# Three edge passes of a two-layer graph network: register loads, id buffers, PSUM operands and the order of work

## What was changed

In the gather pass and the last pass SyncE makes one register load a step, of all entries of the step, where it made two; the table gets a column with the block to store `LATE0` or `LATE1` steps later, and the store stands behind the loads. The gather pass has eight buffers for ids, edge attributes and sources instead of four (four for the gathered rows and the sums as before), and ScalarE takes the sources two steps ahead instead of one. In the scatter pass VectorE reads the ramp, which is copied to PSUM once, and the gathered vectors for the dots from PSUM; the mixed products lie in the bank of the turned products; TensorE begins each step with the second layer of two steps before and ends it with the hot transposes, and ScalarE's copies are put in a like order.

```diff
@@ -19,6 +19,7 @@
...
+LATE0, LATE1 = 6, 6
...
@@ -543,8 +544,9 @@
...
-            nc.vector.memset(ints[:, :, 3], 0).then_inc(ints_ready, 1)
-            dve.wait_ge(ints_ready, 5)
+            nc.vector.memset(ints[:, 0:behind, 3], 0).then_inc(ints_ready, 1)
+            nc.vector.tensor_copy(ints[:, behind:ng, 3], wide[0:1, 3, 0:ng - behind]).then_inc(ints_ready, 1)
...
@@ -1367,7 +1369,7 @@
...
-    U = UNROLL
+    U, SLOTS = LONG_UNROLL, 4
...
@@ -1384,63 +1386,72 @@
...
-            def store(i, u):
-
-                sp.wait_ge(acc_ready, i * 2 + 2)
-                settle(sp, C)
-                found = load_ints(nc, mybir.EngineType.SP, ints[0:1, bass.ds(i * 2, 2), 2], [agg.shape[0] - 1] * 2)
-                for h in range(2):
-                    sp.dma_start(agg[bass.ds(found[h], 1), :, :].rearrange("g p f -> p (g f)"), acc[u][:, h, :],
-                                 cond=found[h] != 0).then_inc(acc_out[u], 16)
+            def store(u, h, to):
+
+                sp.dma_start(agg[bass.ds(to, 1), :, :].rearrange("g p f -> p (g f)"), acc[u][:, h, :], cond=to != 0)\
+                    .then_inc(acc_out[u], 16)
...
                 def step(i, u, k):
-                    if not before(i, 5):
-                        store(i - 5, (u - 5) % U)
-
+                    limits = [rec.shape[0] - G, C["blocks"] * P, agg.shape[0] - 1, agg.shape[0] - 1]
                     if not before(i, U):
                         sp.wait_ge(msg_ready, i - (U - 1))
                         sp.wait_ge(spread_ready, i - (U - 1))
                         settle(sp, C)
-                    found = load_ints(nc, mybir.EngineType.SP, ints[0:1, bass.ds(i * 2, 2), 0], [rec.shape[0] - G] * 2)
+                    found = load_ints(nc, mybir.EngineType.SP, ints[0:1, bass.ds(i * 2, 2), :].rearrange("o g w -> o (g w)"),
+                                      limits * 2)
                     for h in range(2):
-                        at = found[h]
+                        at = found[4 * h]
                         sp.dma_start(ids[u][:, 2 * h:2 * h + 2, :], group_rows(records, at)).then_inc(in_[u], 16)
                         sp.dma_start(eT[u][:, h * G:(h + 1) * G], attributes[:, bass.ds(at, G)]).then_inc(in_[u], 16)
-                loop_pairs(sp, n, step, peel=2, step=U)
+                    if not before(i, LATE0):
+
+                        sp.wait_ge(acc_ready, (i - LATE0) * 2 + 2)
+                        settle(sp, C)
+                        for h in range(2):
+                            store((u - LATE0) % SLOTS, h, found[4 * h + 3])
+                loop_pairs(sp, n, step, peel=1, step=U)
...
@@ -1481,14 +1492,15 @@
...
             def step(i, u, k):
-                if not is_last(i, n):
-                    take_sources(*shifted(i, u, k, 1))
+                if not (isinstance(i, int) and i >= n - 2):
+                    take_sources(*shifted(i, u, k, 2, U))
                 if not before(i, 1):
-                    scale(*shifted(i, u, k, -1))
+                    scale(*shifted(i, u, k, -1, U))
                 hidden(i, u, k)
                 if not before(i, 1):
-                    spread(*shifted(i, u, k, -1))
+                    spread(*shifted(i, u, k, -1, U))
             take_sources(0, 0, 0)
+            take_sources(1, 1, 0)
...
@@ -1626,15 +1639,16 @@
...
-        xps, yps = a.ps("x"), a.ps("y")
+        xps, ramp_ps = a.ps("x"), a.ps("ramp")
+        yps = xps[:, 2 * P:2 * P + TILES * MV]
...
@@ -1680,7 +1696,7 @@
...
-                nc.vector.tensor_tensor(hot[v][:, :, :], bcast(C["node_ramp"][:, :], 1, TILES), bcast(local[v][:, :], 2, P),
+                nc.vector.tensor_tensor(hot[v][:, :, :], bcast(ramp_ps[:, 0:P], 1, TILES), bcast(local[v][:, :], 2, P),
...
@@ -1702,7 +1718,8 @@
...
-                nc.vector.tensor_tensor(dots[:, :, :, :], vectors(v), bcast(ids[u][:, :, R_SH:R_SH + 3], 3, MV), ALU.mult)\
+                gathered = nps[:, :].rearrange("p (j f) -> p j f", j=TILES)[:, :, MS:D].rearrange("p j (c f) -> p j c f", c=3)
+                nc.vector.tensor_tensor(dots[:, :, :, :], gathered, bcast(ids[u][:, :, R_SH:R_SH + 3], 3, MV), ALU.mult)\
...
@@ -1793,30 +1813,32 @@
...
             def step(i, u, k):
                 if not before(i, 1):
                     hidden(*shifted(i, u, k, -1, U))
+                if not before(i, 2):
+                    take_products(*shifted(i, u, k, -2, U))
+                if not before(i, 1):
                     take_near(*shifted(i, u, k, -1, U))
-                if not before(i, 3):
-                    take_mixed(*shifted(i, u, k, -3, U))
+                if not before(i, 2):
+                    take_mixed(*shifted(i, u, k, -2, U))
+                take_features(i, u, k)
                 take_transposed(i, u, k)
-                if not before(i, 2):
-                    take_products(*shifted(i, u, k, -2, U))
                 take_tail(i, u, k)
...
@@ -1854,6 +1878,7 @@
...
+                    pe.wait_ge(dots_ready, i)
...
@@ -1865,7 +1890,7 @@
...
-                    pe.wait_ge(xev, i)
+                    pe.wait_ge(y_out, i)
...
@@ -1896,24 +1918,26 @@
...
             def step(i, u, k):
+                if not before(i, 2):
+                    second_layer(*shifted(i, u, k, -2, U))
                 if not before(i, 1):
                     first_layer(*shifted(i, u, k, -1, U))
-                    pick(*shifted(i, u, k, -1, U))
-                transposes(i, u, k)
                 if not before(i, 2):
                     turn_products(*shifted(i, u, k, -2, U))
                 if not before(i, 1):
-                    second_layer(*shifted(i, u, k, -1, U))
+                    pick(*shifted(i, u, k, -1, U))
                 if not before(i, 2):
                     mix_products(*shifted(i, u, k, -2, U))
+                turn_features(i, u, k)
+                turn_hot(i, u, k)
...
@@ -1965,28 +1989,29 @@
...
+            def store(u, to):
+
                 sp.dma_start(agg[bass.ds(to, 1), :, :].rearrange("g p f -> p (g f)"), acc[u][:, :], cond=to != 0)\
                     .then_inc(acc_out[u], 16)
 
             def step(i, u, k):
-                if not before(i, 6):
-                    store(i - 6, (u - 6) % U)
-
                 if not before(i, U):
                     sp.wait_ge(summed, i - (U - 1))
                     settle(sp, C)
-                first = load_ints(nc, mybir.EngineType.SP, ints[0:1, bass.ds(i, 1), 0], limits[0:1])[0]
-                sp.dma_start(row[u][:, :, 0:ROW_B], group_rows(rows_b, first, G1)).then_inc(in_[u], 16)
+                found = load_ints(nc, mybir.EngineType.SP, ints[0:1, bass.ds(i, 1), :].rearrange("o g w -> o (g w)"), limits)
+                sp.dma_start(row[u][:, :, 0:ROW_B], group_rows(rows_b, found[0], G1)).then_inc(in_[u], 16)
+                if not before(i, LATE1):
+
+                    sp.wait_ge(acc_ready, i - LATE1 + 1)
+                    settle(sp, C)
+                    store((u - LATE1) % U, found[3])
...
```

More of the change, by code:

```diff
@@ L474, in _, with group_table @@
             nc.vector.tensor_tensor(place_i[:, :], place[:, :], padding[:, :], ALU.add).then_inc(stored, 1)
-def group_table(nc, C, stage, count, nb, n_edges, size, ng, meta_dram, table, ints):
+def group_table(nc, C, stage, count, nb, n_edges, size, ng, behind, meta_dram, table, ints):
     cols = -(-ng // P)
@@ L545, in _ @@
             nc.vector.tensor_copy(ints[:, :, 2], wide[0:1, 3, :]).then_inc(ints_ready, 1)
-            nc.vector.memset(ints[:, :, 3], 0).then_inc(ints_ready, 1)
-            dve.wait_ge(ints_ready, 5)
+            nc.vector.memset(ints[:, 0:behind, 3], 0).then_inc(ints_ready, 1)
+            nc.vector.tensor_copy(ints[:, behind:ng, 3], wide[0:1, 3, 0:ng - behind]).then_inc(ints_ready, 1)
+            dve.wait_ge(ints_ready, 6)
         @block.sync
@@ L1377, in edges_gnn0 @@
         src = [a.sb(f"src{i}", [P, TILES], I32) for i in range(U)]
-        gath = [a.sb(f"gath{i}", [P, TILES, D]) for i in range(U)]
+        gath = [a.sb(f"gath{i}", [P, TILES, D]) for i in range(SLOTS)]
         hid = a.sb("hid", [P, TILES * P])
@@ L1386, in edges_gnn0 @@
         dot = a.sb("dot", [P, TILES, MV])
-        acc = [a.sb(f"acc{i}", [P, 2, AGG0]) for i in range(U)]
+        acc = [a.sb(f"acc{i}", [P, 2, AGG0]) for i in range(SLOTS)]
         hps, ramp_ps = a.ps("h"), a.ps("ramp")
@@ L1391, in edges_gnn0 @@
         in_ = [a.sem(f"in{i}") for i in range(U)]
-        gath_in = [a.sem(f"gath_in{i}") for i in range(U)]
-        acc_out = [a.sem(f"acc_out{i}") for i in range(U)]
+        gath_in = [a.sem(f"gath_in{i}") for i in range(SLOTS)]
+        acc_out = [a.sem(f"acc_out{i}") for i in range(SLOTS)]
         fc1, act1, w_ready, scaled = (a.sem(s) for s in ("fc1", "act1", "w_ready", "scaled"))
@@ L1419, in step @@
                         settle(sp, C)
-                    found = load_ints(nc, mybir.EngineType.SP, ints[0:1, bass.ds(i * 2, 2), 0], [rec.shape[0] - G] * 2)
```

(113 more changed lines are left out.)

2 lines of the change are left out of this document (added).

## The program it belongs to

```python
h = jnp.maximum(_layernorm(x, axis=-1), 0.0)
x = x + _L0_gnn_ref(h, ...)                  # 12,500 nodes, 200,000 edges
h = jnp.maximum(_layernorm(x, axis=-1), 0.0)
x = x + _L1_gnn_ref(h, edge_attr_3, edge_attr_64, ...)

# layer 0, by destination
weight = jax.nn.silu(edge_length_embedded @ W_fc1) @ W_fc2      # 10 -> 100 -> 192
gs, gv = x1s[edge_src], x1v[edge_src]                           # 64 scalars, 32 vectors
edge_feat = jnp.concatenate([w0 * gs * e_s, w3 * (einsum('euc,ec->eu', gv, e_v) / SQRT3),
                             w1 * gs x e_v, w2 * gv * e_s], axis=-1)
agg = jax.ops.segment_sum(edge_feat, edge_dst, num_segments=n)

# layer 1, gathers by destination and sums by source
w = jax.nn.relu(edge_feature @ W_fc1) @ W_fc2                   # 64 -> 64 -> 224
xs, xv = s[dst], v[dst]
tp = jnp.concatenate([w0 * xs, w3 * dot(xv, sh1), w1 * xs x sh1, w2 * xv, w4 * cross(xv, sh1)], axis=-1)
agg = jax.ops.segment_sum(tp, src, num_segments=N)
```

## Baseline

| | before |
|---|---|
| time, median of 3 runs | 8175.86 us (8175.76 to 8176.56) |
| profiled execution | 8154.78 us, span 8152.8 us |
| PE busy | 7161.1 us (88%) |
| DVE busy | 6311.8 us (77%) |
| ACT busy | 4798.1 us (59%) |
| POOL busy | 3880.2 us (48%) |

### One profiled run, no edit

How to read it: one execution, slowest core, us unless ns; L and a number is a source line. 1 busy time by engine, 2 the same in 40 slices (tenths; PEclk the granted TensorE clock), 3 DMA queues, 4 the chain that set the end, 5 groups by cost and what they waited for, 6 DMA issues and landing times. The chain is left out here.

```text
span 8152.8 us, 178404 instructions
## 1 busy us (share of the span) xinstructions
PE 7161.1 (88%) x30300; PEld 4669.9 (57%) x30300; DVE 6311.8 (77%) x17113; ACT 4798.1 (59%) x19030; POOL 3880.2 (48%) x4034
## 2 busy tenths in 40 slices
PE   5884699999999999989978888888888889999997
PEld 1110235555555555548867777777777744555556
DVE  6997677888888888854457777777777789999995
ACT  0595116777777777753334444444444479999993
POOL 0000237777777777742257777777777710000002
PEclk9999999999999999985589999999999999999999
DMA  0002222233333333363345555555555467777778
GB/s 15 4 0 91 65 69 68 74 74 76 77 78 78 80 83 83 84 62 117 116 135 178 178 176 176 174 171 175 168 171 165 116 193 248 250 251 250 248 245 264
DMA packets 1133110, 1085.51 MB, mean 133 GB/s; under 512 B 419394, under 2 KB 1040742, under 8 KB 1132350
## 3 DMA queue, kind: packets, MB, share of 16 engines
q1 hardware_dynamic: 938958, 630.55, 27.7%
q0 software_dynamic: 194096, 454.39, 18.3%
HBM read 724.70 MB, written 622.82 MB: 165 GB/s over the span
## 5 line engine op out<-in xcount | busy, mean ns | idle before, releaser
L1931 POOL DMA_INDIRECT rows_by_source<-route_row,route_at x1760 | 1857.1, 1055 | 586.4 <-issue 541.6
L1441 POOL DMA_INDIRECT edge_gath<-x,edge_src x1760 | 1753.8, 996 | 667.8 <-issue 548.6
L2058 PE MATMUL edge_a<-edge_row,edge_hot 128*128 128x384 f32 x3904 | 1332.2, 494 | 84.3 <-ACT edge_row L1999 76.0
L1999 ACT ACTIVATE edge_row<-edge_row 128x32 f32<-128x32 f32 x5856 | 1272.4, 308 | 140.6 <-DMA edge_row<-rows_by_source 135.9
L1577 PE MATMUL edge_a<-edge_msg,edge_hot 128*128 128x384 f32 x3520 | 1279.1, 507 | 0.7 <-DVE edge_acc L1514 0.7
L2058 PEld LDWEIGHTS edge_a<-edge_row,edge_hot 128*128 128x128 f32 x3904 | 702.7, 189 | 713.3 <-issue 272.9
L1577 PEld LDWEIGHTS edge_a<-edge_msg,edge_hot 128*128 128x128 f32 x3520 | 644.9, 193 | 711.8 <-issue 317.9
L1472 ACT ACTIVATE edge_msg<-edge_ws,edge_ids 128x64 f32<-128x64 f32 x3520 | 882.4, 335 | 2.2 <-DVE edge_ws L1549 2.2
L1349 POOL DMA_DIRECT2D out<-node_out x98 | 53.0, 540 | 1533.9 <-DVE node_out L1287 1531.9
L1882 PE MATMUL route_w<-all_fc,route_hid 128*128 128x224 f32 x3520 | 739.5, 353 | 0.0
L1593 PE MATMUL edge_w<-all_fc,edge_hid 100*128 100x192 f32 x3520 | 682.1, 337 | 64.3 <-ACT edge_hid L1480 59.1
(11 more groups left out here) (280 smaller groups left out, 13963.2 us busy)
## 6 DMA issues: line engine op xcount, KB each, us to landing
edge_row<-rows_by_source SPq DMA_DIRECT2D x488, 650.0 KB
agg<-edge_acc SPq DMA_DIRECT2D x1368, 192.0 KB
route_node<-mixed SPq DMA_DIRECT2D x880, 80.0 KB
route_feat<-in_feat SPq DMA_DIRECT2D x880, 64.0 KB
node_agg<-agg SPq DMA_DIRECT2D x196, 192.0 KB
edge_gath<-x,edge_src POOLq DMA_INDIRECT x1760
rows_by_source<-route_row,route_at POOLq DMA_INDIRECT x1760
mixed<-node_mixed POOLq DMA_DIRECT2D x98, 176.0 KB
```

The costliest lines, as they stand in the source:

```text
L1441: pool.indirect_dma_start(out=gath[u][:, j, :], out_offset=None, in_=x1, in_offset=bass.IndirectOffsetOnAxis(ap=src[u][:, j:j + 1], axis=0 ...
L1931: pool.indirect_dma_start(out=rows_b, out_offset=bass.IndirectOffsetOnAxis(ap=at[u][:, j:j + 1], axis=0), in_=row[u][:, j, :], in_offset=N ...
L1999: last_ = nc.scalar.activation(triple(u, YSH)[:, j, c, :], row[u][:, j, B_Y:B_Y + MV], ACT.Copy, scale=direction(u, c, c + 1)[:, j, :])
L2058: last_ = nc.tensor.matmul(aps[u][:, 0:AGG1], hot[v][:, j, :], row[u][:, j, B_W2V:WIDE], start=j == 0, stop=j == TILES - 1)
```

## On the chip

The edit saved 3.5% of the run time.

The changed kernel takes 7885.52 us (median of four runs, 7875.9 to 7893.14) against 8175.81 us; the ratio is 0.9645, interval 0.9628 to 0.9662, so about 290 us less. The profiled execution took 7880.1 us, span 7878.5 us.

| pass, and what it is measured by | before | after | saved | forecast |
|---|---|---|---|---|
| gather: first to last matmul of the edge weights | 2405.3 | 2285.9 | 119.4 | 40 |
| scatter: first to last row write of GpSimd | 2398.0 | 2248.0 | 150.0 | 120 |
| last pass: first to last scaling of ScalarE | 1384.8 | 1384.6 | 0.2 | 15 |

The account below looks back on a forecast made before the run. GpSimd was to bound the scatter step at 5.13 us, with TensorE nearly full in the gather pass and VectorE in the last; savings 120 + 40 + 15 = 175 us gave 8,000 us, between 7,915 and 8,090.

Parts of the forecast that it names:

- only fill that gap: Gather pass: TensorE busy 199 of 200 us early, 194 late; better feeding fills some 1.7% of about 2,330 us, 40 us.
- deeper buffers: Gather pass: deeper ids buffers, with sources taken two steps ahead, can only fill TensorE's idle time, 40 us.
- two limits of equal length: Scatter pass: GpSimd's four writes, 5.41 us a step, and a VectorE-TensorE loop of the same length; about 120 us saved.
- a loop of VectorE and TensorE: Scatter pass: comparison, transposes, second layer, products; about 0.45 us taken out, so it falls to about 5.0 us.
- the stretch: Scatter pass: one GpSimd write of four takes 1.30 us, not 0.97, beside VectorE's comparison; without it four take about 5.1 us.
- lighter SyncE queue: Last pass: VectorE busy 195 of 200 us; the queue fills 2.5% of about 1,390 us at best, counted as 15 us.

## Review

### Why the prediction was right in direction and too small

The forecast was 8,000 us, in a range of 7,915 to 8,090; the kernel took 7,885.5 us. Faster was right; the saving was put at 175 us and is 290 us. By the traces of the two kernels, which lie 274 us apart, the gather pass gave 119 us and the scatter pass 150. The main cause in the gather pass is that SyncE reads the numbers of a step in one register load, ahead of its wait for the sums: that alone, at four buffers, took the pass from 2405.3 to 2289.0 us. In the scatter pass the new order of TensorE and ScalarE alone took it from 2398.0 to 2297.6 us, and the PSUM operands added the last 50 us, to 2248.0.

**The gather pass: the step that failed.** Its saving was put at 40 us, because TensorE was busy 194 to 199 of 200 us and the better feeding could "only fill that gap". It is 119 us (2405.3 to 2285.9 us for 440 steps). The busy share was the wrong measure of room. A step took 5.36 us in the middle of the pass (37.3 ScalarE activations of the hidden layer in 200 us), and 5.11 us where nothing came late: in the trace of before, the first-layer matmuls of two successive steps start at 3105.94 and 3111.05 us. The difference, 0.25 us x 440 = 110 us, could be read before. The changed kernel does each middle step in 5.10 us with TensorE at 200.00 of 200 us. Over the whole pass 7,919 matmuls counted as 2350.1 us busy out of 2415 us before (1230 to 3645 us), and 7,918 as 2272.4 us out of 2297 us after (1230 to 3527 us). So about 40 us of the gain came out of idle time, as much as the forecast allowed, and 78 us out of time that the record counts as busy; the second layer's matmuls alone count 682.1 us before and 652.1 us after. The granted clock, 0.98 and 0.99 over these two stretches, has a small share in that at most: from 1500 to 1700 us it is 1.00 in both kernels, and 706 matmuls were done where it had been 685.

**What in the gather pass did it.** Not the deeper buffers, which the forecast named: with SyncE's old program and eight buffers the pass took 2414.6 us, with the sources taken two steps ahead besides, as the forecast wanted them, 4652.5 us, and with four buffers, sources one step ahead and the new program 2297.8 us. Nor moving the store behind the loads: with four buffers, one register load a step and the store still ahead of the loads it took 2289.0 us. What is left is the register loads: two of 0.63 us each stood between SyncE's wait for the sums and the next step's loads, and with none there SyncE was done 3.35 us after the sums, where it had been 4.71 us. ScalarE copies the sources before it makes the hidden layer, so late loads delay both; its wait for them, 1.48 us a step before (1500 to 3200 us), fell to 1.02 us with the register load moved and the store left in place, which fits into the 1.1 us a step that ScalarE has free. The second layer, which needs the hidden layer, waited 309 us for ScalarE before, 58 us in that run and 60 us in the changed kernel. Whether fewer register loads or their place ahead of the wait weighs more was not separated, and the 2414.6 and the 2289.0 us come from one execution each.

**The scatter pass: the right pace after, one limit too many before.** The forecast saw two limits of equal length: GpSimd's four writes, one of them stretched beside a VectorE operation with two SBUF inputs, and a loop of VectorE and TensorE. Without the stretch and with a shorter loop the step was to become 5.13 us, bounded by GpSimd. The end state is right: 973 ns a write and 0.305 us between writes give 5.11 us. But the stretch, which the forecast priced, was not what held the pass before. With the operands in PSUM and the old order, the writes were all short and the pass took 2395.9 us against 2398.0 us; GpSimd merely idled 143 us longer. What held it was the loop: comparison, hot transposes, second layer, products, 5.44 us a step. Taking the feature and product transposes out of it (1.74 to 1.30 us from the comparison's start to the second layer's; forecast 0.45 us less) makes the loop 5.00 us. The new order with the operands still in SBUF took 2297.6 us: it alone brings 100 us, and the PSUM operands bring the other 50 us only once the loop is shorter than four writes. GpSimd had seemed saturated because in each step one write of four ran into the comparison: from 4600 to 5600 us this happened in all 184 steps, and each of these writes ended 0.84 to 0.86 us after the comparison did. So the stretch tied GpSimd's pace to VectorE's and took up just the slack that GpSimd had, 1.30 - 0.97 = 0.33 us, which is 5.44 - 5.11 (and the mean of 1.055 us is 0.973 + 0.33 / 4). That pricing the stretch gave a figure near the gain of 150 us rests on this tie, which the forecast had not seen, and is luck in so far.

The Trainium skill, "SBUF — State Buffer", section "Who interferes with whom", states that a VectorE instruction with two SBUF inputs contends with a GpSimd instruction that reads SBUF. The traces agree: a write, which takes its row numbers from a buffer in SBUF, took 1.30 and 1.19 us beside the comparison with the ramp in SBUF, and with the ramp in PSUM none of 1760 took more than 1.01 us.

The size was off by 30 us (120 forecast, 150 measured): the step before was taken as 5.41 us from a count of 148 writes in 200 us, where 2398.0 / 440 is 5.45 us, and the step after as 5.13 us, where it is 5.11 us.

**The last pass.** 15 us were expected from a lighter SyncE queue and none came (1384.8 and 1384.6 us). This step of the forecast failed too: the pass's small waits end with the arrival of rows, and one register load less did not bring the rows forward (ScalarE waited 135.9 us for them before and 145.1 us after).

### What to carry to other kernels

- Measure the room in a pass by the shortest step the trace shows against the mean step, not by the busy share of the busiest engine: in the gather pass 5.11 us against 5.36 us, and a busy share of 97% hid a gain of 5%.
- When two loops of a pass have the same length and one contains an operation stretched by the other, suspect that the stretch is slack being used up, and shorten the other loop first: here removing the stretch alone gave 2 us, shortening the loop alone 100 us, both together 150 us.
- In a queue engine's step, read all numbers in one register load ahead of its waits; here two loads of 0.63 us between a wait and the transfers behind it had put these off by 1.36 us.

### What the runs showed of the hardware

- A SyncE register load costs nearly the same for two numbers (median 0.63 us) as for eight (0.69 us) in the gather pass, and for one (0.26 us before) as for four (0.30 us after) in the last pass; why the loads of the last pass are so much shorter was not looked into. The Trainium skill, "DMA: Bandwidth & Descriptors", section "Latency and other measured facts", gives a floor of about 600 ns for it. The medians of the gather pass lie just above, but its shortest load took 0.46 us and the last pass is far below, so the measurement decides.
- Interference between VectorE and GpSimd can lock the phase of the two: before the change one write of four was stretched in each step and ended 0.84 to 0.86 us after VectorE's comparison, and removing the interference alone changed the pass by 2 us of 2398.
- A prefetch that asks one step earlier can be ruinous if the queue that serves it waits for results: with sources two steps ahead and the old queue, in which the loads of a step stand behind the store of finished sums, a step took 10.6 us instead of 5.5.
